# Gate and up loads on one queue, two partition maxima in a row on GpSimd, and another order of heads in the query and key buffers

### Which function is being tuned?

```python
def xattn(query, ctx, group_prob, mask, ...):      # 16 x 512 rows of 512, 16 heads
    q = split_heads(query @ wq_k + wq_b)
    k, v = split_heads(ctx @ wk_k + wk_b), split_heads(ctx @ wv_k + wv_b)
    logits = einsum('bhqd,bhkd->bhqk', q, k) / sqrt(32) + (1 - mask) * -1e9
    attn = softmax(logits) * group_prob[:, None]
    return einsum('bhqk,bhkd->bhqd', attn, v) @ wo_k + wo_b

def ffn(x, w_gate, w_up, w_down):                   # 512 -> 1408 -> 512
    h = silu(fp4_linear(x, w_gate)) * fp4_linear(x, w_up)
    return fp4_linear(h, w_down)                    # both operands to the 4-bit grid, blocks of 16

x = x + tanh(g_xattn) * xattn(layernorm(x), ctx, fside, mask, ...)
x = x + tanh(g_ffn) * ffn(layernorm(x), w_gate, w_up, w_down)
```

### What was edited?

It has three parts. The `w_up` loads are issued by SyncE, each right behind the gate load of the same chunk, and no longer by ScalarE. On GpSimd the second maximum over partitions (`all_max(5, 6, 7)`) comes right behind the first, ahead of `low(0)` instead of behind it. In `qs` and `ks` the four heads that one DMA writes to a partition stand side by side (slots 4a to 4a+3) and no longer four slots apart (a, a+4, a+8, a+12); the scores read slot `NG * i + u` (NG is 4) instead of `4 * u + i`, which is the same head.

```diff
@@ SyncE, loads @@
             for c in range(NCH):
                 load_gu(sp, 0, w_gate, c)
+                load_gu(sp, 1, w_up, c)
@@ SyncE, queries @@
                             for a in range(4):
-                                sp.dma_start(qs[32 * part:32 * part + 32, a:H:4, :],
+                                sp.dma_start(qs[32 * part:32 * part + 32, 4 * a:4 * a + 4, :],
                                              src[32 * a:32 * a + 32, :, :]).then_inc(qs_in, 16)
@@ SyncE, keys @@
-                                sp.dma_start(ks[32 * part:32 * part + 32, a:H:4, :],
+                                sp.dma_start(ks[32 * part:32 * part + 32, 4 * a:4 * a + 4, :],
                                              src[32 * a:32 * a + 32, :, :]).then_inc(ks_in, 16)
@@ GpSimd @@
             all_max(4, 0, 4)
-            low(0)
             all_max(5, 6, 7)
-            low(1)
-            low(2); low(3)
+            low(0); low(1); low(2); low(3)
@@ ScalarE @@
             ac.dma_start(cx[0:SK, :], ctx[0]).then_inc(cx_in, 16)
-            for c in range(NCH):
-                load_gu(ac, 1, w_up, c)
             ac.wait_ge(small_in, 96)
@@ TensorE, scores @@
-                        j = 4 * u + i
+                        j = NG * i + u
                         last = mm(ps_s[u % 2][:, i * SK:(i + 1) * SK], qs[0:96, j, :],
                                   ks[0:96, j, :], start=True, stop=True)
```

### Where does the old version spend its time?

How to read it: one execution, slowest core, us unless ns; L and a number is a source line. 1 busy time by engine, 2 the same in 40 slices (tenths; PEclk the granted TensorE clock), 3 DMA queues, 4 the chain that set the end, 5 groups by cost and what they waited for, 6 DMA issues and landing times.

```text
span 2211.2 us, 47544 instructions
## 1 busy us (share of the span) xinstructions
PE 1965.7 (89%) x15944; PEld 1107.3 (50%) x15944; DVE 1983.8 (90%) x4924; ACT 1268.0 (57%) x3432; POOL 1360.5 (62%) x1507
## 2 busy tenths in 40 slices
PE   0144899999999999999999999999999999999996
PEld 0143455555555555555555555554555555555542
DVE  4999799999989899899999899899999999999984
ACT  3255666565665566565666556665566556665530
POOL 1425567666666667676666666676666666666641
PEclk9966999999999999999999999999999999999998
DMA  7113466665666565665666565666566655666542
GB/s 245 30 23 57 87 116 122 126 107 112 112 122 120 97 114 117 123 118 106 115 117 117 105 112 112 123 119 111 109 118 117 118 110 108 117 118 119 99 73 46
DMA packets 768517, 239.75 MB, mean 108 GB/s; under 512 B 744336, under 2 KB 744336, under 8 KB 768272
## 3 DMA queue, kind: packets, MB, share of 16 engines
q1 hardware_dynamic: 765001, 233.05, 55.2%
q10 hardware_dynamic: 3271, 3.66, 0.5%
HBM read 41.95 MB, written 16.78 MB: 27 GB/s over the span
## 4 chain that ended last, share of the span: by engine, by line
PE 40%; SPq 23%; DMA 8%; POOL 7%; DVE 6%; issue 4%; ACT 4%; POOLq 0%; DVEq 0%; ACTq 0%
SPq L528 13%; PE ps_f L1319 5%; SPq L542 5%; PE ps_f L1320 5%; PE ps_f L1321 5%; PE ps_d L1319 5%; PE ps_d L1320 5%; PE ps_d L1321 5%; DMA ha<-hhl 4%; POOL se L640 2%; DMA gp<-in_fside_BxSxS 2%; POOL se L636 2%; ACT p L868 2%; DMA xqT<-xhl 1%; PE ps_p L1320 1%
## 5 line engine op out<-in xcount | busy, mean ns | idle before, releaser
L1319 PE MATMUL ps_f<-WGU,xqT 128*128 128x512 f16 (+1 forms) x1536 | 559.5, 364 | 12.0 <-DMA xqT<-xhl 8.0
L1320 PE MATMUL ps_f<-WGU,xqT 128*128 128x512 f16 (+1 forms) x1536 | 558.9, 364 | 0.0
L1321 PE MATMUL ps_f<-WGU,xqT 128*128 128x512 f16 (+1 forms) x1536 | 558.7, 364 | 0.0
L792 ACT ACTIVATE sg<-ps_f,un 128x256 f32<-128x256 f32 (+1 forms) x384 | 168.3, 453 | 561.4 <-PE ps_f L1321 560.7
L824 ACT ACTIVATE se<-se,nmax 128x120 f32<-128x120 f32 x1024 | 388.2, 381 | 0.7
L636 POOL TENSOR_TENSOR se<-se,gp 128x480 f32<-128x480 f32 x256 | 307.9, 1203 | 122.0 <-ACT se L824 122.0
L640 POOL TENSOR_TENSOR se<-se,rden 128x480 f32<-128x480 f32 x256 | 290.3, 1134 | 109.8 <-DVE rden L1179 87.5
L1319 PE MATMUL ps_d<-WD,ha 128*128 128x512 f16 x704 | 267.9, 381 | 24.4 <-DMA ha<-hhl 23.9
L1149 DVE CUSTOM_DVE_ANT_0 se<-ps_s,neg 128x120 f32<-128x120 f32 x1024 | 224.1, 276 | 65.9 <-POOL neg L651 48.1
L1320 PE MATMUL ps_d<-WD,ha 128*128 128x512 f16 x704 | 267.4, 380 | 0.0
L1321 PE MATMUL ps_d<-WD,ha 128*128 128x512 f16 x704 | 267.3, 380 | 0.0
(11 more groups left out here) (176 smaller groups left out, 4625.7 us busy)
## 6 DMA issues: line engine op xcount, KB each, us to landing
xin<-in_x SPq DMA_DIRECT2D x64, 256.0 KB, 3.0
qs<-qhi SPq DMA_DIRECT2D x512, 32.0 KB, 1.9
out_rows<-x SPq DMA_DIRECT2D x64, 256.0 KB, 2.9
qs<-qlo SPq DMA_DIRECT2D x256, 32.0 KB, 1.9
mraw<-in_mask_BxSxS_ik SPq DMA_DIRECT2D x64, 60.0 KB, 1.9
gp<-in_fside_BxSxS SPq DMA_DIRECT2D x64, 60.0 KB, 1.9
ks<-khi SPq DMA_DIRECT2D x128, 30.0 KB, 1.9
cx<-in_ctx SPq DMA_DIRECT2D x15, 240.0 KB, 3.7
```

What stands on the lines that cost most here:

```text
L792: act.activation(sg[:, c % 2, 0:w], ps_f[c % 2][:, 0:w], ACT.Silu, scale=un[:, 4:5])\
L1319: mm(out_, a[0], b[0], start=first, stop=False)
L1320: mm(out_, a[0], b[1], start=False, stop=False)
L1321: return mm(out_, a[1], b[0], start=False, stop=last)
```

### What were the times without the change?

| | before |
|---|---|
| time, median of 3 runs | 2212.2 us (2209.48 to 2212.76) |
| the profiled execution's own time | 2212.98 us |
| its span | 2211.2 us |
| TensorE busy (PE) | 1965.7 us, 89% |
| VectorE busy (DVE) | 1983.8 us, 90% |
| ScalarE busy (ACT) | 1268.0 us, 57% |
| GpSimd busy (POOL) | 1360.5 us, 62% |
| PE busy from 300 to 1300 us | 972.10 of 1000 us, granted clock 1.00 |
| DVE busy from 300 to 1300 us | 926.97 of 1000 us |
| packets under 512 B | 744336 of 768517 |

### Faster or slower?

New time over old: 0.994, so faster.

| | before | after |
|---|---|---|
| time, median of 3 runs | 2212.2 us | 2198.02 us (2197.15 to 2199.22) |
| ratio of after to before | | 0.994, 95% interval 0.9917 to 0.9962 |
| span of the profiled execution | 2211.2 us | 2196.2 us |
| VectorE's first rounding of weights begins at | 80.63 us | 76.96 us |
| store of tile 5 to store of tile 57, by their issues | 1605.8 us | 1592.1 us |

The kernel is 14 us faster, not 40. In the traces the first rounding comes 3.7 us earlier. The first store comes 5.2 us earlier, and the stores of tiles 5, 29 and 57 (counted from 1) come 4.1, 10.1 and 17.8 us earlier; 15.3 us are left at the last. So the start gave some 4 us and the steady part 10 to 14.

The account below looks back on a forecast made before the run. The prediction took TensorE, idled by DMA behind SyncE's issues, to bound the steady part and VectorE the start. It summed 2212.2 - 28 (steady part) - 12 (start) = 2172 us, range 2154 to 2196.

Parts of the forecast that it names:

- the start: Setup, where VectorE sets the pace: maximum first and up chunks arriving in order were to gain 12 us.
- the steady part: Tiles after the setup, where TensorE sets the pace: cheaper query and key copy issues were to gain 28 us.
- 12.8 us of VectorE's idle time: Setup: VectorE idled 9.24 us for the second maximum and 3.60 us for a gate load; most was to go.
- the mechanism: Steady part: TensorE's waits for query copies (27.3 us in 1500) and hidden rows (9.2) stand behind SyncE's serial issues.
- the price of an issue: SyncE's query and key copies: 0.2 us off each of 0.64, about 2.3 us off a normal tile, 4.6 off a key tile.
- TensorE's wait for the queries: Steady part: 2.1 us on average, 3.3 at most; nearly all was to vanish, about 35 us over some 1900 us.
- the waits for the hidden rows: Steady part: TensorE's waits for transposed hidden rows behind SyncE's issues, counted as 12 us more beside the queries' 35.
- The prediction's way to a slower end: Setup loads: one queue at about half the joint rate, last chunk some 25 us late, about 2225 us; chance of slower 0.04.

### Why was the prediction wrong?

The change was forecast to gain 12 us at the start and 28 us in the steady part. It gained about 4 and 10, and 2198.02 us lies above the range's end at 2196. Of the 26 us that are missing, some 18 are the steady part's, where the issue of a copy hardly got cheaper, and some 8 the start's, where a collision of two engines took back most of what was won.

**The main cause at the start: the second maximum put first on GpSimd made its subtractions run together with VectorE's small operations, and the two exclude each other.** The step that failed took it that 12.8 us of VectorE's idle time would go and nothing come back. The idle time did shrink, and the block behind it began 15.9 us earlier; but the block, 6.0 us long before, took 23.5, since operations of 0.34, 0.53 and 0.89 us now took 4.08, 4.26 and 4.62, each ending just behind a subtraction of 4.1 to 4.3 us on GpSimd. Two operations further on were freed from GpSimd in their turn and gave 5.2 us back (3.77 to 0.16 us and 2.12 to 0.53), so that the first rounding still came 3.7 us earlier. Before, GpSimd had stood still for 6.16 us ahead of the second maximum and 7.13 us behind it, and VectorE had used the second gap without anyone having planned it. With GpSimd's old order put back into the changed kernel the block took 6.0 us, the first rounding began at 68.66 us instead of 76.96 (80.63 before the change), and the time was 2187.9 us, 10.1 less. With the new order kept and the subtractions held back until the block was through, it was 2189.52. So of the change's three parts this one costs about 10 us. With the loads moved to one queue and nothing else changed, the first rounding came 12.3 us earlier and the kernel took 2203.17 us beside 2213.72, very near the 12 that were forecast for the moved loads and the moved maximum together. The small operations kept their old durations there while loads were landing, so the loads do not slow them.

Two pages bear on it. "SBUF — State Buffer" of the Trainium skill, in "Who interferes with whom", has VectorE and GpSimd share a pair of ports as an exclusive lock, taken by VectorE's `tensor_scalar` in a two-port mode and, against a GpSimd operation that reads SBUF, by two inputs in SBUF, while a reduction never contends. The traces agree: beside the subtractions `TENSOR_SCALAR` went from 0.34 to 4.08 us and `TENSOR_TENSOR` from 0.53 to 4.26, while a `TENSOR_REDUCE` took 2.29 us beside one and 2.28 with GpSimd idle, and four of them 8.18 beside subtractions (before) and 8.19 with GpSimd idle (after). "GPSIMD Engine Reference" of the Trainium skill, in "2.1 Instruction dispatch", puts about 6 us on the first call of freshly loaded code, which no profile instruction shows. Here the gaps between a partition maximum and a subtraction or multiplication of two tensors, in either direction, are 5.8 to 8.2 us, each time anew. With two maxima in a row the second began 0.1 us after VectorE had its input ready.

**The steady part: the mechanism was right and its size wrong.** The step that failed was the price of an issue: pieces of 1 KB in place of 256 bytes were to bring it from 0.64 us to the 0.45 of a mask load. It went to 0.62 (by the median of single issues from 0.60 to 0.59). A key tile's 24 copies were to get 4.6 us shorter, and SyncE's whole stretch with them got 0.5 us shorter in the median (17.3 to 16.8). TensorE's wait for the queries there fell by 0.7 us, from 2.1 to 1.4 on average, where it was to vanish. With the heads' order changed alone the kernel took 2202.36 us beside 2213.72, and the distance between two stores 52 tiles apart fell by 9.5 us: that is this part's worth, about 10 us with an interval of 7 to 14. The fall of 0.5 us in SyncE's stretch and of 0.1 in the landing time (1.9 to 1.8 us) come near the 0.7 of the waits. The match is rough: in an execution with the copies as before and only the loads moved, the average wait was 1.8 us.

**What TensorE's waits in the steady part come from was read rightly.** With 11 of 12 key copies left out in all batch elements but the first, the waits for queries were gone from 400 to 1900 us and the time was 2161.32 us; with all 12 issued at a quarter of their bytes it was 2196.48, near the 2198.02 of the change. So TensorE waits for SyncE's issues in key tiles, by their number more than by their bytes. The first of these runs saved 37 us where the waits for queries, 16.9 us from 400 to 1900 us and 23.6 in the whole kernel, gave less: the waits for the hidden rows, whose transpose is issued behind the same copies, fell too, from 11.1 to 2.4 us in that stretch. In the change itself they had not fallen (9.2 to 11.1), against the forecast.

**One queue carries the loads as fast as two.** The prediction's way to a slower end supposed half the rate. Between 30 and 45 us DMA moved 203 to 218 GB/s in stretches of 5 us with all chunks on one queue, and 184 to 217 with two queues before. "DMA: Bandwidth & Descriptors" of the Trainium skill, in "Issuing engines are not separate DMA queues", says that the DMAs of all engines run on the same 16 DMA engines and that more issuers save issue time alone; the rates agree. The loads do set the next limit: in the three kernels in which the small operations were fast and the loads on one queue, VectorE waited 4.7 to 5.1 us for the last up rows.

What stays open: why an issue did not get cheaper with fewer and larger pieces, and how much of the 1.5 us with a quarter of the key bytes is real, as those executions spread over 10.8 us.

### What carries over to other kernels?

Before you move work on GpSimd to an earlier place, list what VectorE will do at that time: here a 4 us subtraction of two SBUF tensors held up VectorE's `TENSOR_TENSOR` operations and its `TENSOR_SCALAR` operations on hundreds of columns, each until it was through, but not the reductions, and a gap on GpSimd can be what keeps VectorE quick. Where many small copies are issued by one engine, count the issues on the path, not pieces or bytes, and take the price of an issue from the same kind of transfer (SBUF to SBUF here, 0.59 us), not from another (a mask load, 0.45).

### What did the runs show of the hardware that was not expected?

- A SyncE issue of a 32 KB copy inside SBUF cost 0.60 us with 128 pieces of 256 bytes and 0.59 with 32 pieces of 1 KB (medians), and a 30 KB key copy kept 0.59 at a quarter of its bytes.
- `TENSOR_TENSOR` operations on GpSimd behind a maximum over partitions began 7.1 to 8.2 us later, and maxima behind a `TENSOR_TENSOR` 5.8 to 6.3 us later, with no instruction in the profile between them. A `MEMSET` behind a maximum had no such gap.
- A VectorE `TENSOR_SCALAR` with one input took 4.08 us instead of 0.34 beside GpSimd subtractions; the subtractions grew from 4.05 to at most 4.33.
